# Normalisation roots by logarithm and exponential on ScalarE, scores gathered, and the next tile's first projections moved ahead

**Profile.** One profiled execution on the slowest core, in us unless ns is written; L12 is line 12 of the kernel. 1 busy time (PEld: TensorE's weight loads), 2 busy tenths in 40 slices (PEclk: granted clock), 3 DMA queues, 4 the chain that ended last, 5 costly groups with the idle time before them and its releaser, 6 DMA issues. The chain is left out here.

```text
span 4476.9 us, 99468 instructions
## 1 busy us (share of the span) xinstructions
PE 3652.9 (82%) x32450; PEld 2817.7 (63%) x32642; DVE 3835.1 (86%) x8839; ACT 2839.6 (63%) x5178; POOL 2175.2 (49%) x2780
## 2 busy tenths in 40 slices
PE   5775888888888888888888888888888888888886
PEld 3443666666666666666666666666666666666664
DVE  7996888888888888888888888888888888888886
ACT  4553666666666666666666666666666666666664
POOL 2332645545545545545554455554545455455452
PEclk8997999999999999999999999999999999999998
DMA  1001000000000000000000000000000000000000
GB/s 47 0 0 35 21 0 0 0 0 4 24 0 0 0 0 4 24 0 0 0 0 4 24 0 0 0 0 4 23 0 0 0 0 4 3 0 0 0 0 19
DMA packets 29050, 26.73 MB, mean 6 GB/s; under 512 B 8596, under 2 KB 26306, under 8 KB 27618
## 3 DMA queue, kind: packets, MB, share of 16 engines
q1 hardware_dynamic: 28898, 24.85, 2.2%
HBM read 22.75 MB, written 2.10 MB: 6 GB/s over the span
## 5 line engine op out<-in xcount | busy, mean ns | idle before, releaser
L1116 POOL TENSOR_TENSOR b_qk<-b_qk,b_other 128x512 f32<-128x512 f32 x768 | 967.3, 1281 | 866.4 <-DVE b_other L881 866.4
L1123 POOL TENSOR_TENSOR b_qk<-b_qk,b_inv 128x512 f32<-128x512 f32 x768 | 776.6, 1043 | 604.3 <-DVE b_inv L126 604.3
L1008 ACT ACTIVATE b_sq<-b_proj 128x512 f32<-128x512 f32 x768 | 457.4, 596 | 651.9 <-PE b_proj L1160 615.0
L1210 PE MATMUL b_mix<-b_y,b_wvo 128*128 128x128 f32 x6144 | 764.2, 283 | 77.8 <-ACT b_y L1026 77.8
L1210 PEld LDWEIGHTS b_mix<-b_y,b_wvo 128*128 128x128 f32 x6144 | 722.9, 196 | 129.2 <-ACT b_y L1026 123.1
L879 DVE TENSOR_TENSOR b_qk<-b_proj,b_table 128x512 f32<-128x512 f32 x768 | 525.4, 684 | 121.2 <-ACT b_sq L1008 119.3
L1019 ACT ACTIVATE b_kT<-b_turned 64x512 f32<-64x512 f32 x768 | 453.0, 590 | 258.3 <-PE b_turned L1169 253.8
L1158 PE MATMUL b_proj<-b_w_hi,b_x_hi 128*128 128x512 f32 x768 | 367.6, 479 | 252.1 <-DVE b_other L881 180.6
L881 DVE TENSOR_TENSOR b_other<-b_proj,b_table 128x512 f32<-128x512 f32 x768 | 523.3, 681 | 0.0
L884 DVE TENSOR_REDUCE b_ss<-b_sq 128x8 f32<-128x512 f32 x768 | 487.6, 677 | 0.0
L1199 PE MATMUL b_scores<-b_kT,b_qT 128*32 128x128 f32 x12288 | 415.1, 276 | 49.4 <-issue 49.4
(11 more groups left out here) (222 smaller groups left out, 6808.8 us busy)
## 6 DMA issues: line engine op xcount, KB each, us to landing
b_wqk<-in_Wqkv_dram SPq DMA_DIRECT2D x6, 1024.0 KB, 5.6
b_wvT<-in_WvT_dram SPq DMA_DIRECT2D x6, 512.0 KB, 7.8
b_wo<-in_Wo_dram SPq DMA_DIRECT2D x6, 512.0 KB, 9.6
a_xin<-in_xT_dram SPq DMA_DIRECT2D x1, 2048.0 KB, 7.8
a_xtok<-in_x_dram SPq DMA_DIRECT2D x8, 256.0 KB, 6.7
out_dram<-c_tok SPq DMA_DIRECT2D x8, 256.0 KB, 2.3
b_wqk<-in_W_dram SPq DMA_DIRECT2D x6, 341.0 KB, 3.0
b_qk_scale<-in_qk_scale_dram SPq DMA_DIRECT2D x6, 128.0 KB, 5.6
```

What stands on the lines that cost most here:

```text
L1008: act.activation(sq[:, j, :], proj[j % 2][:, :], ACT.Square).then_inc(squared.sem, 1)
L1116: pool.tensor_tensor(qk[:, i, j, :], qk[:, i, j, :], other[:, j, :], ALU.add).then_inc(rope_summed.sem, 1)
L1123: pool.tensor_tensor(x, x, inv[:, i, 8 * j:8 * j + 8].unsqueeze(2).to_broadcast([P, 8, DH]), ALU.mult).then_inc(normed.sem, 1)
L1210: mm = pe.matmul(mix[:, 0, 0:P], wvo[:, 2 * c + h, :], y[:, c, h, :], start=(h == 0 and c == 0), stop=(h == 1 and c == PAIRS - 1))
```

**Timings so far.**

| what | value |
|---|---|
| median of 3 runs | 4479.01 us |
| the profiled execution | 4478.67 us, span 4476.9 us |
| TensorE matmul busy | 3652.9 us (82%) |
| TensorE weight load busy | 2817.7 us (63%) |
| VectorE busy | 3835.1 us (86%) |
| ScalarE busy | 2839.6 us (63%) |
| GpSimd busy | 2175.2 us (49%) |
| mean granted TensorE clock | 0.967 |

**Task.**

```python
for i in range(6):
    x = attn_layer(shift_tokens(x), Wqkv[i], q_scale[i], k_scale[i], Wo[i]) + x
    x = ffn_layer(shift_tokens(x), ln_g[i], ln_b[i], W1[i], b1[i], W2[i], b2[i]) + x

def attn_layer(x, Wqkv, qs, ksc, Wo):        # 16 heads of 64, windows of 32
    q, k, v = heads of x @ Wqkv
    q = q / norm(q) * qs;  k = k / norm(k) * ksc
    q = q * cos * scale + rotate_half(q) * sin * scale
    k = k * cos / scale + rotate_half(k) * sin / scale
    # each window of 32 queries sees its own and the preceding 32 keys
    attn = softmax(where(mask, -max, 8 * q @ k.T));  return (attn @ v) @ Wo

def ffn_layer(x, g, bln, W1, b1, W2, b2):
    xn = (x - mean(x)) / sqrt(var(x) + 1e-5) * g + bln
    a, gate = split(xn @ W1 + b1);  return a * gelu(gate) @ W2 + b2
```

**Change tried.**

- Norms: `ss` is widened by four columns for the layer norm's variances. ScalarE takes the logarithm and then exp(-0.5 x); VectorE does one Newton step instead of the seed and three steps. The table set that holds logarithm and exponential is preloaded after each Gelu group.
- The feed-forward input copy (tile 2) and the layer norm's scaling (tile 3) go from VectorE to ScalarE.
- TensorE's order: probabilities turned, queries turned, tokens turned (into `mix[:, 1]`), projections 2 and 3, keys turned, both scores, projections 0 and 1 of the next tile, both mix halves, map. In tile 3 the projections 0 and 1 of the next sequence stand behind the feed-forward's first products and ahead of its last.
- ScalarE's order and the banks of the feed-forward products change to match.

```diff
+        def norm_columns(prev, t, cur, n, it):
...
+            return slice(0 if cur else 32, 32 + TILES if prev and t == 3 else 32), n if cur else it * TILES
+
         def rounds(engine, body):
 
...
-                    if prev and t == 2:
-                        wait(dve, attn_added, it * TILES - 1)
-                        for h in range(2):
-                            ch = slice(DH * h, DH * h + DH)
-                            cp = dve.tensor_copy(xf[ch, :], at_slot(ch, before)[:, PAD - h:PAD - h + L])
-                        cp.then_inc(f_staged.sem, 1)
...
-                        wait(dve, normed, n - 2)
...
-                    tick, f_tick = ticker(norm_step, n), ticker(f_norm_step, it - 1)
-                    lanes = []
...
-                        f_tick(st)
-                        lanes.append((f_tick, var[:, :], dev[:, :], dev_half[:, :]))
-                    if cur:
-                        tick(dve.tensor_scalar(ss[:, :], ss[:, :], 1e-24, None, ALU.max))
-                        lanes.append((tick, ss[:, :], inv[:, i, :], half[:, :]))
-                    if prev and t == 3:
-                        f_tick()
+                        st.then_inc(f_norm_step.sem, 1)
+                        wait(dve, f_norm_step, it - 1, 0)
                         dve.memset(pause[:, :], 0.0)
                         for k in range(TILES):
                             st = dve.bn_aggr(mv[:, k, :], stats[:, k, :])
-                        f_tick(st)
-                        f_tick()
-                        f_tick(dve.tensor_scalar(var[:, :], mv[:, :, 1], LN_EPS, None, ALU.add))
-                    for lane in lanes:
-                        lane[0]()
-                    if lanes:
-                        rsqrt(dve, lanes)
+                        st.then_inc(f_norm_step.sem, 1)
+                        wait(dve, f_norm_step, it - 1, 1)
+                        dve.tensor_scalar(ss[:, 32:], mv[:, :, 1], LN_EPS, None, ALU.add).then_inc(f_norm_step.sem, 1)
+                        wait(dve, f_norm_step, it - 1, 2)
+                    if cur or prev and t == 3:
+                        x, y, h = ss[:, cols], inv[:, i, cols], half[:, cols]
+                        dve.tensor_scalar(x, x, 1e-24, None, ALU.max).then_inc(norm_step.sem, 1)
...
+                    half_heads = lambda x, j: x[:, 8 * j:8 * j + 8]
+                    wide = lambda x, j: half_heads(x, j).unsqueeze(2).to_broadcast([P, 8, 2 * WIN])
+                    s3 = [scores[:, j, :].rearrange("p (h k) -> p h k", k=2 * WIN) for j in range(2)]
+                    if l1:
+                        for j in range(2):
+                            wait(dve, scored, n - 1, j)
+                            dve.tensor_reduce(half_heads(top, j), s3[j], AX.X, ALU.max).then_inc(top_found.sem, 1)
+                    if cur or prev and t == 3:
+                        wait(dve, rooted, round)
+                        dve.scalar_tensor_tensor(out=h, in0=y, scalar=-0.5, in1=y, op0=ALU.mult, op1=ALU.mult).then_inc(norm_step.sem, 1)
+                        wait(dve, norm_step, round, 1)
+                        dve.tensor_tensor(h, h, x, ALU.mult).then_inc(norm_step.sem, 1)
+                        wait(dve, norm_step, round, 2)
+                        dve.scalar_tensor_tensor(out=y, in0=h, scalar=1.5, in1=y, op0=ALU.add, op1=ALU.mult).then_inc(norm_step.sem, 1)
                     if prev and t == 3:
-                        for k in range(TILES):
-                            st = dve.tensor_scalar(xn[:, k, :], xn[:, k, :], mv[:, k, 0:1], dev[:, k:k + 1], ALU.subtract, ALU.mult)
-                        st.then_inc(f_normed.sem, 1)
+                        wait(dve, norm_step, round, 3)
+                        dve.scalar_tensor_tensor(out=shift[:, :], in0=mv[:, :, 0], scalar=-1.0, in1=inv[:, i, 32:],
+                                                 op0=ALU.mult, op1=ALU.mult).then_inc(f_norm_step.sem, 1)
 
...
-                    if prev and t == 3:
-                        wait(dve, f_scaled, it - 1)
-                        dve.tensor_tensor(xn_lo[:, :], xnT, xn_hi[:, :].bitcast(F32), ALU.subtract).then_inc(f_low.sem, 1)
...
                     if prev and t == 3:
+                        wait(dve, f_scaled, it - 1)
+                        dve.tensor_tensor(xn_lo[:, :], xnT, xn_hi[:, :].bitcast(F32), ALU.subtract).then_inc(f_low.sem, 1)
                         for c in range(len(CHUNKS)):
                             hide(c)
...
+                    if l1:
+                        place_qk(0)
+                        place_qk(1)
                     if cur and t < TILES - 1:
-                        stage(t + 1)
+                        stage(t + 1, s)
+                    elif cur and following is not None:
+                        stage(TILES, following)
                     if cur:
+                        wait(act, keys_turned, n)
+                        act.activation(keys[:, t, :, :].rearrange("p w d -> p (w d)"), mix[:, 1, :], ACT.Identity).then_inc(keys_placed.sem, 1)
                         square(2)
                         square(3)
+                    if prev and t == 2:
+                        wait(act, attn_added, it * TILES - 1)
+                        wait(act, f_out, it - 2)
+                        for h in range(2):
+                            ch = slice(DH * h, DH * h + DH)
+                            cp = act.activation(xf[ch, :], at_slot(ch, before)[:, PAD - h:PAD - h + L], ACT.Identity)
+                        cp.then_inc(f_staged.sem, 1)
 
                     def open_gate(c):
...
 
                     if l1:
-                        place_qk(0)
-                        place_qk(1)
                         place_qk(2)
-                    if l2:
-                        place(0)
-                        place(1)
+                        place_qk(3)
+                    if cur or prev and t == 3:
+                        cols, round = norm_columns(prev, t, cur, n, it)
+                        wait(act, norm_step, round, 0)
+                        act.activation(log[:, cols], ss[:, cols], ACT.Ln).then_inc(logged.sem, 1)
+                        wait(act, logged, round)
+                        wait(act, normed, round - 2)
+                        act.activation(inv[:, i, cols], log[:, cols], ACT.Exp, scale=-0.5).then_inc(rooted.sem, 1)
                     if l1:
-                        place_qk(3)
                         o = (t - 1) % 2
                         wait(act, qk_placed, n - 1)
                         act.activation(kT[:, 1 - o, :, :, 0:WIN].rearrange("p c n t -> p (c n) t"),
                                        kT[:, o, :, :, P:].rearrange("p c n t -> p (c n) t"), ACT.Identity).then_inc(carried.sem, 1)
+                    if l2:
+                        place(0)
+                        place(1)
                     if prev and t == 2:
                         wait(act, f_turned, it - 1)
-                        act.activation(xn[:, :, :].rearrange("p t d -> p (t d)"), proj[1][:, :], ACT.Identity).then_inc(f_copied.sem, 1)
-                    if cur:
-                        wait(act, keys_turned, n)
-                        act.activation(keys[:, t, :, :].rearrange("p w d -> p (w d)"), proj[0][:, :], ACT.Identity).then_inc(keys_placed.sem, 1)
+                        act.activation(xn[:, :, :].rearrange("p t d -> p (t d)"), flat(turned[1]), ACT.Identity).then_inc(f_copied.sem, 1)
                     if l2:
                         place(2)
                         place(3)
-                    if prev and t == 3:
-                        wait(act, f_back, it - 1)
-                        for x in (xn_hi[:, :], xnT):
-                            act.activation(x, proj[1][:, :], ACT.Identity, scale=vec[:, LN_G:LN_G + 1],
-                                           bias=vec[:, LN_B:LN_B + 1]).then_inc(f_scaled.sem, 1)
                     if l1:
                         for j in range(2):
                             wait(act, subtracted, n - 1, j)
                             act.activation(prob[:, 8 * j:8 * j + 8, :], prob[:, 8 * j:8 * j + 8, :], ACT.Exp).then_inc(exped.sem, 1)
                     if prev and t == 3:
+                        wait(act, f_norm_step, it - 1)
+                        for k in range(TILES):
+                            cp = act.activation(xn[:, k, :], xn[:, k, :], ACT.Identity, scale=inv[:, i, 32 + k:33 + k], bias=shift[:, k:k + 1])
+                        cp.then_inc(f_normed.sem, 1)
+                        wait(act, f_back, it - 1)
+                        for x in (xn_hi[:, :], xnT):
+                            act.activation(x, flat(turned[0]), ACT.Identity, scale=vec[:, LN_G:LN_G + 1],
+                                           bias=vec[:, LN_B:LN_B + 1]).then_inc(f_scaled.sem, 1)
...
-                        if j == 1 and t < TILES - 1:
+                        if j == 1 and (t < TILES - 1 or following is not None):
                             stage_low(t + 1)
...
-
```

(123 more changed lines are left out.)

16 lines of the change are left out of this document (4 added, 12 removed).

**Outcome.** New time over old: 1.0419, so slower.

| | before | after |
|---|---|---|
| median | 4479.64 us (4477.56 to 4482.86, four runs) | 4668.66 us (4663.03 to 4669.66, four runs) |
| ratio | | 1.0419 (95% interval 1.0401 to 1.0437): slower |
| span of the profiled run | 4476.9 us | 4661.2 us |
| TensorE matmul busy | 3652.9 us | 3791.3 us |
| VectorE busy | 3835.1 us (86%) | 3276.7 us (70%) |

The account below looks back on a forecast made before the run. Before the change VectorE and TensorE were both nearly full, in a ring. Tiles of 18.6 + 18.6 + 19.7 + 29.5 = 86.4 us a sequence, 4.0 us more, 190 us over 48 sequences; forecast 4640 us, range 4440 to 4780.

Parts of the forecast that it names:

- VectorE is relieved: On VectorE, fewer small root steps and no normalisation once a sequence: together about 14 us of an 82.4 us sequence.
- this would not set the time: VectorE alone setting the pace would gain over 10%; not expected, because TensorE's new order moves scores from around the mix.
- TensorE would wait for the key copies: Before the scores, which directly follow the last turns, TensorE waits for ScalarE's key copies: 1.5 us a plain tile.
- the second mix half would wait: Between the mix halves, TensorE waits for ScalarE's two placing copies, which the scores covered: about 1.1 us.
- the map would wait: Between mix and map, TensorE waits for ScalarE's mix copies, which the scores covered: about 0.7 us.
- the turns behind the probabilities would wait: Before the query turns, TensorE waits for turned probabilities, which the projections used to cover: 0.4 us.
- old waits would end: On TensorE, waits for rotations, keys and the short issues end: about 1.8 us, against 3.7 us of new waits.
- tile 2 stays near 19.7 us: The tile copying the feed-forward input goes from 19.7 to about 19.7 us; ScalarE makes that copy ahead of the key copies.
- the feed-forward tile near 29.5 us: The feed-forward tile stays near 29.5 us: shorter normalisation, but it now holds two projections of the next tile.
- The rival: ScalarE places keys and mixes at once, TensorE's new gaps stay under 1 us a tile: about 4290 us; faster 0.22.

**Why the prediction was right, and where its terms were off.**

The main cause of the measured slowdown is the new order on TensorE: with both score halves computed in one block ahead of the mix, nothing stands any more between the two mix halves, between mix and map, or between the last turned keys and the scores, and TensorE waits at these places for ScalarE's copies. With the gathered scores as the only change to the kernel before (and ScalarE's order following), it took 4720.23 us where the kernel before took 4477.81 us beside it: the order alone costs 242 us. The whole change took 4668.66 us. With the scores put back between the mix halves and the other parts kept, except that the next tile's projections moved from ahead of the mix to between scores and map, it took 4289.99 us.

The forecast was 4640 us, slower, with 190 us worked out for 48 sequences, which added to 4479 gives 4669 us; 4668.66 us was measured. The mechanism was right. That the worked-out sum is hit to a microsecond is luck, since its terms miss in both directions. Below, a plain tile is one of the tiles 0 and 1, which take 16.7 to 16.8 us before. The steps in order:

1. That VectorE is relieved, by about 14 us a sequence with the gaps. Right: its busy time fell from 3835.1 to 3276.7 us, 11.6 us a sequence without gaps.
2. That this would not set the time. Right: in the kernel after, in a stretch of 700 us, VectorE waits 105.2 us in 33 tiles, 3.2 us each, for the softmax's exponential from ScalarE. With the roots taken back to VectorE this wait was 59.4 us, so about 46 us of the time saved were spent in it.
3. That TensorE would wait for the key copies, 1.5 us in a plain tile. Measured 1.45 us in tile 1 and 1.09 us in tile 0 (right behind the feed-forward part). In tile 2, where the feed-forward input's copy on ScalarE comes ahead of them, it was 2.74 us.
4. That the second mix half would wait about 1.1 us. Measured 0.68 us of wait and 0.47 us of stretch, 1.15 us.
5. That the map would wait 0.7 us. Wrong: 0.27 us after, 0.28 us before. Since the second mix half is stretched by its own wait, the first copy of it overlaps its end (the copy starts at 2274.95, the half ends at 2275.32). With the projections between the halves, where nothing is stretched, the wait was 0.68 us.
6. That the turns behind the probabilities would wait 0.4 us. Measured 0.34 us.
7. That 1.8 us of old waits would end, the short ones put down to "issue" among them. Measured 1.20 us: 0.43, 0.23 and 0.54 us ended and the 0.28 us before the map remained. The 0.25 us of "issue" before the scores was no wait but a product without a record. The misses of 5 and 7 nearly cancel: 1.54 us more a plain tile where 1.9 us was forecast (18.3 to 18.4 us instead of 18.6).
8. That tile 2 stays near 19.7 us and the feed-forward tile near 29.5 us. The medians were 19.58 and 29.14 us. The mean of tile 2 was 20.27 us: in 19 of 48 it takes 21.1 us, because TensorE, after waiting 2.75 us for the key copies, runs part of the scores at half speed (in one, 1.94 instead of 1.08 us for one half). The prediction did not have this term. It makes 35 us in all in a kind of tile forecast as even, and stands in for the 35 us by which the plain tiles fell short of the forecast (145 us measured, 180 forecast).
9. The rival, that ScalarE would keep up and the shorter VectorE work would be passed on at about 4290 us. It did not happen with the order as changed. A time of 4289.99 us came out once the scores were put back. That it is the rival's number almost exactly is chance as well; that kernel has another order than the one the rival was about.

What the other parts of the change are worth depends on the order. With the scores gathered, the other parts of the change are worth 52 us (4668.66 against 4720.23 us). With the scores back they are worth 188 us (4289.99 against 4477.81 us), though part of this comes from where the projections then stand: scores back with the projections left ahead of the mix was not run.

A second rival was that ScalarE's new operations cost the time. With the roots taken back to VectorE and the rest of the change kept, the kernel took 4725.62 us, 1.2% more and not less. In tiles 0 to 2 the logarithm and exponential take 0.23 us each, ahead of a copy for which ScalarE waits anyway. In the feed-forward tile they do hold up a copy: the logarithm waits there for the variances, and the second mix half waits 1.82 us instead of 0.68. The later layer norm costs more than that when the roots are on VectorE. No further table load is needed: the traces have 134 loads of 1283 ns before and after, two a sequence in the layers. The Trainium skill, page "ScalarE: Activation LUTs", section "Table sets: the hidden batching unit", says that logarithm and exponential lie in one set; by that, the trace agrees, with 16 loads in 700 us, all of them around Gelu (8 pairs).

A third rival is TensorE's clock. Over all tiles it stood at its lower level for 121 us before and 208 us after. At most half of the difference, 44 us, is lost time (an estimate that takes TensorE to be busy throughout), against 189 us measured. In the kernel with nothing but the gathered scores it was 58 us, less than before, and that kernel still lost 242 us. So the clock adds to the loss of the whole change, in tile 2 above all, and is not its main cause.

That the waits between the mix halves are a cause and not only a sign was shown by covering them alone: with the next tile's projections moved between the halves, a plain tile fell from 18.28 to 17.46 us and the kernel to 4579.16 us. How the worth of the other parts divides among roots, layer norm and projecting ahead was not run in full. TensorE's waits for rotations fell from 58.7 us (30.9 + 13.9 + 13.9) before to 3.5 us after in the stretch from 2000 to 2700 us. They were 49.7 us with only the scores gathered and 3.2 us with the roots back on VectorE, so neither the gathering nor the roots ended them. What is left is the new place of the projections and the turned tokens, with their banks.

**What to carry to other kernels.**

Where an engine produces something that another must copy before the first can go on, the independent work in between is not filler to be tidied up: it is what hides the copy. Before gathering work into a block, list for each step what it covers and price the hand-over without it (here 1.15 us of wait and stretch for two copies, which 1.4 us of mask and score products used to cover). And a busy share of 86% does not make an engine the bottleneck: a change that took 558 us from it, other moves included, was worth 52 us under the one order of TensorE and 188 us under the other.

**What the runs showed of the hardware that was not expected.**

TensorE's granted clock fell inside the attention part after waits of 1.8 and 2.7 us. In a tile 2 of the kernel with the roots put back, behind a wait of 2.75 us, the following 1.3 us ran at a granted clock of 0.98 and the next 2.4 us at 0.50, that is the lower of the two levels, 1.2 instead of 2.4 GHz; one half of the scores took 1.94 us instead of 1.08. In a feed-forward tile of the kernel after, a wait of 1.82 us was followed by a map of 5.33 us instead of 3.84, at 0.69 on average:

```profile
2213.50:2225.75 12.25, 8.63 (x110) 6.51 (x108) 10.97 (x30) 8.39 (x19) 5.45 (x5) 1.00 0.00 0
2225.75:2227.60 1.85, 1.61 (x8) 0.97 (x8) 1.42 (x4) 1.05 (x3) 1.72 (x2) 0.94 0.00 0
2227.60:2232.80 5.20, 5.16 (x32) 5.16 (x33) 3.07 (x5) 3.04 (x7) 4.32 (x8) 0.69 0.00 0
```

The granted clock is the third number from the end. Feed-forward tiles had this before the change too, in 30 of 48; tile 2 had it in 1 of 48 before and in 19 of 48 after. The other tiles 2 with the same wait kept the full clock (19.6 us against 21.1). The Trainium skill, page "TensorE: Matmul & The Clock Gate", section "What's actually happening", states that the clock is gated to these two levels by how busy the engine has lately been; by that rule, the trace agrees in kind. So a wait can cost more than its length: here up to 1.5 us on top of 2.74 us.
